# Another order of a period's work in the attention loop of a fused two-layer block, with one more period at its end

## The chip, the cores and the metric

One NeuronCore of a Trainium2 chip runs the whole program. The metric is the device time of one execution in microseconds (us), the median of three runs. The engines are named as in the profile: PE is TensorE, DVE is VectorE, ACT is ScalarE, POOL is GpSimd and SP is SyncE. Each has its own list of instructions, works through it in order, and waits for the others by semaphores.

## What is computed

Two layers on 8 sequences of 256 tokens by 256 channels. The change lies in the first attention layer and in the router of the first mixture-of-experts layer:

```
x = x + tanh(g_xattn[0]) * attention(layernorm(x), ctx)         # 16 heads, 77 context rows
x = x + tanh(g_ffn[0]) * experts(layernorm(x))                  # top-1 of 8 experts, at most 256 tokens each
x = x + tanh(g_xattn[1]) * autocorrelation(layernorm(x), ctx)
x = x + tanh(g_ffn[1]) * quantised_mlp(layernorm(x))

# inside attention:  softmax(Q K^T / 4) V, then the output projection
# inside experts:    logits = layernorm(x) @ wg;  idx = argmax(logits)
#                    position = running count of earlier tokens with the same idx  (over all 2048 tokens, in order)
#                    tokens with a position below 256 go to row idx * 256 + position of a table in HBM
```

## The kernel before

The program is written out by hand, one block per engine. In the attention loop a *batch* is one sequence of 256 tokens, in two tiles of 128. A function `body(r)` is called on each engine for r = 0 to 9 (`for n in range(B + 2)`, lines 580, 895, 1247 and 1530), and one such call is a *period*. Inside a period the engine works on several batches, in a fixed order that the code of `body` gives: `b` is batch r, `n` batch r+1, `n2` batch r+2, `p` batch r-1, and r-2 and r+3 stand written out. A step whose batch doesn't exist is left out, so the first and last periods are shorter.

A batch goes through these steps. DVE takes layer-norm statistics (`norm1`, line 1405), POOL makes the scales (`scales1`, 550) and ACT applies them (`norm1`, 1175). PE transposes (`turn_in`, 728) and projects the queries (`proj`, 741); ACT copies both out (`copy_in`, `copy_proj`). For each tile t PE computes `scores(n, t)` (751), DVE subtracts the maxima (`less_max`, 1408), ACT takes the exponential (`probs`, 1140), DVE sums (`sums`, 1425) and POOL divides (`normalise`, 531). One period later PE transposes the probabilities in six groups of four (`turn(b, t, g)`, 768; group g of tile t), ACT copies each group (`copy_probs`, 1151), PE multiplies by the values (`attend`, 791) and ACT copies (`copy_attended`, 1145). Then PE projects (`project`, 805), DVE adds to the residual and takes new statistics (`residual1`, `norm2`), POOL makes scales (`scales_of`), ACT applies them (`norm2`, 1180). PE transposes that (`turn_router`, 814), ACT copies (`copy_router`, 1187), PE computes the eight logits (`router`, 824). DVE finds the largest (`choose`, 1444), ACT takes the gate's exponentials (`gate`, 1193), PE counts earlier tokens by a product with a triangle of ones (`positions`, 831), DVE turns the count into a row number (`place`, 1470, in two parts: `place(.., True)` reads the count, `place(.., False)` makes the slots), and POOL sends the rows to HBM by two indirect DMAs (`scatter`, 536).

All of this shares eight banks of the accumulator memory: the score transposes, `turn_in` and `proj` take turns in banks 4 and 5, and `turn_router`, `router` and `positions` all use bank 7. So `turn_router` waits until the first step of `place` for the batch before has read bank 7 (line 817), and `proj(n2)` waits for the copy of `turn(b, 1, 1)` (line 745).

After the loop PE runs `kv_freq`, and the experts start when all rows have been scattered; PE's `kv_time` of two units stands in period 8 (`r.n == B`). The instructions of all plain matrix products have line 686 in the trace.

Of the kernel before, what the change touches and what calls it, by code (L numbers as in the profile page):

```python
# [98 lines left out]
def build(nc, a, out):  # L99
    with ExitStack() as ctx:  # L100
# [362 lines left out]
        def _(gp):  # L463
# [102 lines left out]
            def body(r):  # L566
                if r.shift(2).valid:
                    keys(r.shift(2))
                if r.shift(-1).valid:
                    scales_of(r.shift(-1), ln2, rs2, ap2, mv2, vare2, rstd2, nmean2, nmr2)  # L570
                if r.shift(1).valid:
                    values(r.shift(1))
                    normalise(r.shift(1), 0)
                if r.shift(-2).valid:
                    scatter(r.shift(-2))
                if r.shift(3).valid:
                    scales1(r.shift(3))
                if r.shift(1).valid:
                    normalise(r.shift(1), 1)
            for n in range(B + 2):  # L580
                body(Round(0, n, B))
# [102 lines left out]
        def _(pe):  # L684
# [158 lines left out]
            def body(r):  # L843
                b, n, n2, p = r, r.shift(1), r.shift(2), r.shift(-1)
                if n.valid:
                    scores(n, 0)
                if b.valid:
                    turn(b, 0, 0)
                    turn(b, 0, 1)
                if p.valid:  # L850
                    project(p)
                if b.valid:
                    turn(b, 0, 2)
                if n2.valid:
                    turn_in(n2)
                if n.valid:
                    scores(n, 1)
                if b.valid:
                    turn(b, 1, 0)
                    turn(b, 1, 1)  # L860
                if r.shift(-2).valid:
                    positions(r.shift(-2))
                if r.n == B:
                    pe.wait_ge(ld["w1a"], 16)
                    pe.wait_ge(ld["dft"], 16)
                    pe.wait_ge(ms.sem, ms.at(p))
                    kv_time(0)
                    kv_time(1)
                if n2.valid:
                    proj(n2)  # L870
                if b.valid:
                    turn(b, 1, 2)
                if p.valid:
                    turn_router(p)
                if b.valid:
                    attend(b)
                if p.valid:
                    router(p)
# [16 lines left out]
            for n in range(B + 2):  # L895
                body(Round(0, n, B))
# [238 lines left out]
        def _(act):  # L1135
# [63 lines left out]
            def body(r):  # L1199
                b, p, n, n2, n3 = r, r.shift(-1), r.shift(1), r.shift(2), r.shift(3)  # L1200
                if p.valid:
                    copy_attended(p)
                if b.valid:
                    copy_probs(b, 0, 0)
                    copy_probs(b, 0, 1)
                    copy_probs(b, 0, 2)
# [4 lines left out]
                if r.shift(-2).valid:  # L1211
                    gate(r.shift(-2))
# [3 lines left out]
                if p.valid:  # L1216
                    norm2(p)
# [4 lines left out]
                if n.valid:  # L1222
                    probs(n, 1)
                if p.valid:
                    copy_router(p)
                if n3.valid:
                    norm1(n3)
# [19 lines left out]
            for n in range(B + 2):  # L1247
# [142 lines left out]
        def _(dv):  # L1390
# [105 lines left out]
            def body(r):  # L1496
                p, n, pp = r.shift(-1), r.shift(1), r.shift(-2)
                if n.valid:
                    less_max(n, 0)
                if pp.valid:  # L1500
                    choose(pp)
# [6 lines left out]
                if pp.valid:  # L1508
                    place(pp, True)
                    place(pp, False)  # L1510
                if r.shift(3).valid:
                    norm1(r.shift(3))
# [17 lines left out]
            for n in range(B + 2):  # L1530
# [353 lines left out]
```

## Time and profile before

| what | us |
|---|---|
| median of three runs | 488.5 (488.05 to 488.62) |
| the profiled execution's own time | 489.45 |
| its span, first to last instruction | 487.5 |
| PE busy | 410.9 (84%) |
| DVE busy | 269.7 (55%) |
| ACT busy | 203.7 (42%) |
| POOL busy | 213.7 (44%) |
| DMA queues' share, largest | 22.8% |

The attention loop lies from about 38 to 183 us of the span. The busy shares are averages over stages that differ much: in the expert stage (about 193 to 311 us) PE works nearly without a gap, while in the attention loop PE, DVE, ACT and POOL hand small pieces to each other. What a period costs is read from the timeline, where a row's bracket gives the idle time of the engine before an instruction and who ended it. The granted clock of PE has two levels, 1.2 and 2.4 GHz, and is shown as a share of the higher one.

### The profile page before, as it was taken

How to read it: one execution, taken by the hardware profiler on the slowest of the kernel's cores; microseconds unless marked ns; L12 is line 12 of the kernel's file. 1: busy time of each engine (PE TensorE's matmuls, PEld its weight loads, DVE VectorE, ACT ScalarE, POOL GpSimd, SP SyncE). 2: the span in 40 equal slices, each digit the busy share in tenths (PEclk: the TensorE clock that was granted, in tenths of full speed). 3: DMA queues.
4: the chain of work that ended last, by engine and by line, in shares of the span. 5: the costliest groups of instructions: out<-in, count | busy, mean ns of one | idle time of the engine just before them, and what ended most of it. 6: DMA issues, size and time to landing. Idle time of an engine off the chain costs nothing.

```text
span 487.5 us, 6505 instructions
## 1 busy us (share of the span) xinstructions
PE 410.9 (84%) x2128; PEld 309.4 (63%) x2128; DVE 269.7 (55%) x567; ACT 203.7 (42%) x373; POOL 213.7 (44%) x327
## 2 busy tenths in 40 slices
PE   4867997798887758999999999989996999398275
PEld 3646786676675534888888888657764788133132
DVE  1367778977975243543011100258768687459885
ACT  0434655755744421522222221354422345697561
POOL 4228656767646222121111111146775675264153
PEclk9987999999997885999999999989998999699697
DMA  8499800000000002555664520230000000000013
GB/s 270 139 338 388 295 2 14 9 24 23 1 22 25 21 19 77 163 190 186 226 226 153 187 94 31 83 121 1 1 1 1 0 0 1 0 2 1 0 65 108
DMA packets 20105, 42.72 MB, mean 88 GB/s; under 512 B 2359, under 2 KB 14482, under 8 KB 17900
## 3 DMA queue, kind: packets, MB, share of 16 engines
q1 hardware_dynamic: 18188, 37.06, 22.8%
q0 software_dynamic: 1888, 5.30, 3.1%
q8 instruction: 15, 0.25, 0.2%
q14 instruction: 14, 0.11, 0.1%
HBM read 31.56 MB, written 11.14 MB: 88 GB/s over the span
## 4 chain that ended last, share of the span: by engine, by line
PE 52%; DVE 19%; issue 12%; POOL 10%; ACT 5%; DMA 1%; POOLq 0%; DVEq 0%; SPq 0%; ACTq 0%
PE ps L686 40%; PE ps L762 3%; PE ps L725 3%; POOL wbuf L621 3%; POOL rstd L511 2%; PE ps L788 2%; DVE pool L1419 2%; DVE den L1428 2%; DVE mx L1413 2%; DVE mx L1414 1%; DVE wbuf L1644 1%; DVE wbuf L1783 1%; DVE pool L1422 1%; DVE hmaxs L1739 1%; DMA w0b<-in_w 1%
## 5 line engine op out<-in xcount | busy, mean ns | idle before, releaser
L686 PE MATMUL ps<-dspT,wbuf 128*128 128x256 f32 x256 | 57.9, 385 | 0.0
L686 PE MATMUL ps<-wbuf,pool 128*128 128x256 f32 x256 | 56.4, 379 | 0.0
L1263 ACT ACTIVATE pool<-ps,b 128x256 f32<-128x256 f32 x64 | 26.7, 470 | 70.5 <-PE ps L686 70.5
L1173 ACT ACTIVATE xn<-x,nmr,rstd 128x256 f32<-128x256 f32 (+1 forms) x64 | 35.0, 594 | 45.7 <-POOL nmr L513 44.1
L686 PEld LDWEIGHTS ps<-dspT,wbuf 128*128 128x128 f32 x256 | 49.0, 194 | 6.9 <-issue 0.3
L686 PEld LDWEIGHTS ps<-wbuf,pool 128*128 128x128 f32 x256 | 48.6, 190 | 6.6
L1587 DVE TENSOR_TENSOR pool<-ps,b 128x512 f32<-128x512 f32 x8 | 5.5, 692 | 84.8 <-PE ps L686 84.8
L596 POOL DMA_INDIRECT expert_rows_by_token<-pool,eids x16 | 15.7, 980 | 83.1 <-DVE pool L1587 80.7
L534 POOL TENSOR_TENSOR pool<-pool,rden 128x1232 f32<-128x1232 f32 x16 | 36.0, 2251 | 11.4 <-DVE rden L1432 11.3
L506 POOL TENSOR_TENSOR nmean<-zeroc,mv 128x2 f32<-128x2 f32 x32 | 7.0, 220 | 76.9 <-DVE mv L1400 76.9
L1155 ACT COPY pool<-ps 104x512 f32<-104x512 f32 x48 | 26.5, 585 | 23.4 <-PE ps L788 23.4
L1396 DVE BATCH_NORM_STATS2 st<-x 128x6 f32<-128x256 f32 x64 | 24.1, 417 | 17.3 <-DMA x<-in_x 7.6
L762 PE MATMUL ps<-pool 64*128 64x154 f32 (+1 forms) x192 | 27.3, 383 | 4.6 <-DVE pool L1422 4.6
L788 PE MATMUL ps<-ident,pool 128*104 128x128 f32 x192 | 28.9, 290 | 2.1 <-POOL pool L534 1.1
L686 PE MATMUL ps<-w1b,w0b 128*128 128x512 bf16 (+1 forms) x96 | 24.0, 398 | 5.6 <-DVE w1b L1717 3.0
L1413 DVE TENSOR_REDUCE mx<-ps 128x12 f32<-128x924 f32 x16 | 17.4, 1089 | 19.9 <-PE ps L762 19.9
L788 PEld LDWEIGHTS ps<-ident,pool 128*104 128x104 f32 x192 | 24.2, 174 | 6.2 <-issue 2.9
L686 PE MATMUL ps<-pool 104*64 104x256 f32 x192 | 26.4, 432 | 1.2 <-ACT pool L1155 0.8
L762 PEld LDWEIGHTS ps<-pool 64*128 64x128 f32 x192 | 20.8, 195 | 9.9 <-issue 7.3
L511 POOL TENSOR_TENSOR rstd<-vare,mhalf 128x2 f32<-128x2 f32 x32 | 24.4, 764 | 3.7 <-ACT xn L1173 1.3
L1428 DVE TENSOR_REDUCE den<-pool 128x16 f32<-128x1232 f32 x16 | 22.6, 1415 | 4.6 <-ACT pool L1143 4.5
L686 PE MATMUL ps<-pool,wbuf 128*128 128x256 bf16 x96 | 17.5, 320 | 8.1 <-DVE wbuf L1783 8.1
(217 smaller groups left out, 842.4 us busy)
## 6 DMA issues: line engine op xcount, KB each, us to landing
wbuf<-in_w SPq DMA_DIRECT2D x16, 1024.0 KB, 5.0
dispatched<-pool SPq DMA_DIRECT2D x4, 514.0 KB, 9.8
dsp<-dispatched SPq DMA_DIRECT2D x8, 257.0 KB, 5.7
expert_rows_by_token<-pool SPq DMA_DIRECT2D x4, 512.0 KB, 13.6
pool<-expert_rows_by_token SPq DMA_DIRECT2D x8, 256.0 KB, 4.5
out<-x SPq DMA_DIRECT2D x8, 256.0 KB, 2.1
x<-in_x SPq DMA_DIRECT2D x1, 1536.0 KB, 8.7
w0b<-in_w SPq DMA_DIRECT2D x4, 256.0 KB, 6.6
```

The lines of the kernel that those rows point to most:

```text
L511: gp.tensor_tensor(o[:], v[:], mhalf[:], ALU.pow).then_inc(rs.sem, 1)
L534: gp.tensor_tensor(prob[:, u, :, 0:TC], prob[:, u, :, 0:TC], rden[:, u][:, :, None].broadcast_to([P, H, TC]), ALU.mult).then_inc(nz.sem, 1)
L596: gp.indirect_dma_start(out=ytok, out_offset=bass.IndirectOffsetOnAxis(ap=eids[:, bass.ds(r.n * 2 + t, 1)], axis=0), in_=yex[:, r.parity, ...
L686: return pe.matmul(o, l, r, start=(k == 0), stop=(k == n - 1))
L762: ins = pe.matmul(ps[:, bank, at * TC:(at + hi - lo) * TC], qT[rows, r.parity, c, t * P:(t + 1) * P], kbd[rows, r.parity, c, lo:hi, :].rea ...
L788: ins = pe.transpose(ps[0:KR, bank, o * P:(o + 1) * P], heads[:, c::KC], ident[:])
L1155: act.copy(probT[0:KR, g * NH:(g + 1) * NH, t * P:(t + 1) * P], ps[0:KR, 4 + (NG * t + g + t) % 2, :].rearrange("p (c s) -> p c s", s=P)). ...
L1173: act.activation(dst(t), x[:, r.n * 2 + t, :], ACT.Identity, bias=nr[:, t:t + 1], scale=rr[:, t:t + 1]).then_inc(ap.sem, 1)
L1263: act.activation(hid[:, r.parity, f], ps[:, 2 + f // 2, (f % 2) * CAP:(f % 2 + 1) * CAP], ACT.Gelu_apprx_tanh, bias=b1[:, bass.ds(r.n * FK ...
L1396: dv.bn_stats(s[:, t], tile_of(r, t)).then_inc(ln.sem, 1)
L1413: dv.tensor_reduce(mx[:, t, 0:whole * SH].rearrange("p (n h) -> p n h", h=SH), s, AX_X, ALU.max)
L1428: dv.tensor_reduce(den[:, t], prob[:, u, :, 0:TC], AX_X, ALU.add).then_inc(dn.sem, 1)
```

## The change

In every one of the four engines that take part, the steps of `body` are put in another order; no step is added or removed, and none changes inside. On PE `turn_router`, `router` and `positions` are for batch r-2 (`pp`) in one and the same period, where before `turn_router` and `router` were for r-1 and `positions` for r-2. `turn_router` stands between two score transposes, `project` after `turn_in`, `router` before `proj`, and `positions` last. ACT, DVE and POOL follow: on ACT `copy_attended` is now of the batch of the same period and last, `norm1` stands before `copy_probs(b, 1, 0)`, and `gate` and `norm2` after the second `probs`. On DVE `place` is for batch r-3 and stands at the front, its second half behind the first `less_max`; `norm1` comes next, and `choose` stands behind the second `less_max`. On POOL `scatter` is for batch r-3. It and `scales1` stand before the first `normalise`, and `scales_of` behind it. The loop has one period more.

POOL's `body`:

```
@@ -566,18 +566,19 @@
             def body(r):
                 if r.shift(2).valid:
                     keys(r.shift(2))
+                if r.shift(1).valid:
+                    values(r.shift(1))
+                if r.shift(-3).valid:
+                    scatter(r.shift(-3))
+                if r.shift(3).valid:
+                    scales1(r.shift(3))
+                if r.shift(1).valid:
+                    normalise(r.shift(1), 0)
                 if r.shift(-1).valid:
                     scales_of(r.shift(-1), ln2, rs2, ap2, mv2, vare2, rstd2, nmean2, nmr2)
                 if r.shift(1).valid:
-                    values(r.shift(1))
-                    normalise(r.shift(1), 0)
-                if r.shift(-2).valid:
-                    scatter(r.shift(-2))
-                if r.shift(3).valid:
-                    scales1(r.shift(3))
-                if r.shift(1).valid:
                     normalise(r.shift(1), 1)
-            for n in range(B + 2):
+            for n in range(B + 3):
                 body(Round(0, n, B))
             gp.wait_ge(tan.sem, 2)
             gp.wait_ge(ld["bias"], 64)
```

PE's `body`:

```
@@ -841,41 +842,40 @@
                 ins.then_inc(pLOC.sem, 1)
 
             def body(r):
-                b, n, n2, p = r, r.shift(1), r.shift(2), r.shift(-1)
+                b, n, n2, p, pp = r, r.shift(1), r.shift(2), r.shift(-1), r.shift(-2)
                 if n.valid:
                     scores(n, 0)
                 if b.valid:
                     turn(b, 0, 0)
                     turn(b, 0, 1)
-                if p.valid:
-                    project(p)
+                if pp.valid:
+                    turn_router(pp)
                 if b.valid:
                     turn(b, 0, 2)
                 if n2.valid:
                     turn_in(n2)
+                if p.valid:
+                    project(p)
                 if n.valid:
                     scores(n, 1)
                 if b.valid:
                     turn(b, 1, 0)
                     turn(b, 1, 1)
-                if r.shift(-2).valid:
-                    positions(r.shift(-2))
                 if r.n == B:
                     pe.wait_ge(ld["w1a"], 16)
                     pe.wait_ge(ld["dft"], 16)
                     pe.wait_ge(ms.sem, ms.at(p))
                     kv_time(0)
                     kv_time(1)
+                if pp.valid:
+                    router(pp)
                 if n2.valid:
                     proj(n2)
                 if b.valid:
                     turn(b, 1, 2)
-                if p.valid:
-                    turn_router(p)
-                if b.valid:
                     attend(b)
-                if p.valid:
-                    router(p)
+                if pp.valid:
+                    positions(pp)
 
             first, second = Round(0, 0, B), Round(0, 1, B)
             v0()
```

ACT's `body`:

```
@@ -1197,34 +1197,35 @@
                                    accum_out=gsum[:, bass.ds(r.n * 2 + t, 1)]).then_inc(gx.sem, 1)
 
             def body(r):
-                b, p, n, n2, n3 = r, r.shift(-1), r.shift(1), r.shift(2), r.shift(3)
-                if p.valid:
-                    copy_attended(p)
+                b, p, n, n2, n3, pp = r, r.shift(-1), r.shift(1), r.shift(2), r.shift(3), r.shift(-2)
                 if b.valid:
                     copy_probs(b, 0, 0)
                     copy_probs(b, 0, 1)
+                if pp.valid:
+                    copy_router(pp)
+                if b.valid:
                     copy_probs(b, 0, 2)
                 if n2.valid:
                     copy_in(n2)
                 if n.valid:
                     probs(n, 0)
-                if r.shift(-2).valid:
-                    gate(r.shift(-2))
+                if n3.valid:
+                    norm1(n3)
                 if b.valid:
                     copy_probs(b, 1, 0)
                     copy_probs(b, 1, 1)
-                if p.valid:
-                    norm2(p)
                 if n2.valid:
                     copy_proj(n2)
                 if b.valid:
                     copy_probs(b, 1, 2)
                 if n.valid:
                     probs(n, 1)
+                if pp.valid:
+                    gate(pp)
                 if p.valid:
-                    copy_router(p)
-                if n3.valid:
-                    norm1(n3)
+                    norm2(p)
+                if b.valid:
+                    copy_attended(b)
             first, second = Round(0, 0, B), Round(0, 1, B)
             act.wait_ge(consts.sem, CONSTS)
             norm1(first)
```

DVE's `body`:

```
@@ -1494,11 +1495,15 @@
                 assert n == sl.per
 
             def body(r):
-                p, n, pp = r.shift(-1), r.shift(1), r.shift(-2)
+                p, n, pp, p3 = r.shift(-1), r.shift(1), r.shift(-2), r.shift(-3)
+                if p3.valid:
+                    place(p3, True)
                 if n.valid:
                     less_max(n, 0)
-                if pp.valid:
-                    choose(pp)
+                if p3.valid:
+                    place(p3, False)
+                if r.shift(3).valid:
+                    norm1(r.shift(3))
                 if p.valid:
                     residual1(p)
                     norm2(p)
@@ -1506,10 +1511,7 @@
                     sums(n, 0)
                     less_max(n, 1)
                 if pp.valid:
-                    place(pp, True)
-                    place(pp, False)
-                if r.shift(3).valid:
-                    norm1(r.shift(3))
+                    choose(pp)
                 if n.valid:
                     sums(n, 1)
             dv.memset(wnat[TAIL:P, IK - 1, :], 1.0).then_inc(wtail, 1)
```

The loops of PE, ACT and DVE get the same `range(B + 3)` as POOL's in the first hunk.

What that makes of the lists is shown for period 4, on two of the engines. ACT before: L1149 is `copy_attended`, L1155 `copy_probs`, L1162 `copy_in`, L1143 `probs`, L1196 `gate`, L1168 `copy_proj`, L1191 `copy_router`, and L1173 is `norm1` where it writes `xn` and `norm2` where it writes `xn2`.

```order
L1149 COPY pool<-ps 128x512
L1155 COPY pool<-ps 104x4x128 x3
L1162 COPY pool<-ps 128x512
L1143 ACTIVATE pool<-pool 128x16x77
L1196 ACTIVATE gexp,gsum<-ps,ntop 128x8 x2
L1155 COPY pool<-ps 104x4x128 x2
L1173 ACTIVATE xn2<-x,nmr2,rstd2 128x256 x2
L1168 ACTIVATE pool<-ps 128x512
L1155 COPY pool<-ps 104x4x128
L1143 ACTIVATE pool<-pool 128x16x77
L1191 COPY pool<-ps 128x512
L1173 ACTIVATE xn<-x,nmr,rstd 128x256 x2
```

The period ended with `norm1`, behind every copy. ACT after, the same period (`copy_attended` follows as its last row):

```order
L1155 COPY pool<-ps 104x4x128 x2
L1191 COPY pool<-ps 128x512
L1155 COPY pool<-ps 104x4x128
L1162 COPY pool<-ps 128x512
L1143 ACTIVATE pool<-pool 128x16x77
L1173 ACTIVATE xn<-x,nmr,rstd 128x256 x2
L1155 COPY pool<-ps 104x4x128 x2
L1168 ACTIVATE pool<-ps 128x512
L1155 COPY pool<-ps 104x4x128
L1143 ACTIVATE pool<-pool 128x16x77
L1196 ACTIVATE gexp,gsum<-ps,ntop 128x8 x2
L1173 ACTIVATE xn2<-x,nmr2,rstd2 128x256 x2
```

`norm1` moved from the end to the middle, ahead of the copies of the second tile; `gate` and `norm2` moved behind the second `probs`.

POOL before, period 4 from `values` on: L527 is `values`, L534 `normalise`, L541 and L546 `scatter`, and L506 to L513 are the scales, here of `norm1`.

```order
L527 TENSOR_TENSOR pool<-pool,keyrows 104x4x64 x3
L534 TENSOR_TENSOR pool<-pool,rden 128x16x77
L541 COPY xn2<-ids 128x2
L546 DMA dispatched<-xn2,slots 2048x257 x2
L506 TENSOR_TENSOR nmean<-zeroc,mv 128x2
L507 TENSOR_TENSOR vare<-mv,epsc 128x2
L511 TENSOR_TENSOR rstd<-vare,mhalf 128x2
L513 TENSOR_TENSOR nmr<-nmean,rstd 128x2
L534 TENSOR_TENSOR pool<-pool,rden 128x16x77
```

The first `normalise` stood ahead of the scatter. POOL after, period 4 from `keys` (L519) on:

```order
L519 TENSOR_TENSOR pool<-pool,keymask 128x308 x2
L527 TENSOR_TENSOR pool<-pool,keyrows 104x4x64 x3
L541 COPY xn2<-ids 128x2
L546 DMA dispatched<-xn2,slots 2048x257 x2
L506 TENSOR_TENSOR nmean<-zeroc,mv 128x2
L507 TENSOR_TENSOR vare<-mv,epsc 128x2
L511 TENSOR_TENSOR rstd<-vare,mhalf 128x2
L513 TENSOR_TENSOR nmr<-nmean,rstd 128x2
L534 TENSOR_TENSOR pool<-pool,rden 128x16x77
```

The scatter and the scales of `norm1` moved ahead of the first `normalise`; the scales of `norm2`, which stood behind `keys`, follow it now.

## Rows read from the trace of the kernel before

**Rows 1.** The page, 40 equal slices of the span: granted PE clock in tenths.
```profile
PEclk9987999999997885999999999989998999699697
```
**Rows 2.** Timeline (start us, us, engine, line, operation, [idle before <- releaser]): each `scores(n,0)`.
```profile
66.99 1.63 PE L762 MATMUL ps<-pool 64*128 64x308 f32 x12
...
84.15 1.63 PE L762 MATMUL ps<-pool 64*128 64x308 f32 x12
...
101.78 1.63 PE L762 MATMUL ps<-pool 64*128 64x308 f32 x12
...
119.06 1.63 PE L762 MATMUL ps<-pool 64*128 64x308 f32 x12
...
136.34 1.63 PE L762 MATMUL ps<-pool 64*128 64x308 f32 x12
```
**Rows 3.** Timeline of period 4: DVE's first steps, its place, PE behind it.
```profile
103.45 1.12 DVE L1413 TENSOR_REDUCE mx<-ps 128x12 f32<-128x924 f32 x1 [1.76 <-PE ps L762]
...
106.41 0.23 DVE L1449 MAX8 top<-ps 128x8 f32<-128x8 f32 x2
...
114.46 0.16 DVE L1482 TENSOR_TENSOR lm<-ps,mask 128x16 f32<-128x16 f32 x1
...
114.78 0.63 PE L821 MATMUL ps<-ident,xn 128*128 128x128 f32 x4 [0.94 <-DVE lm L1482]
...
115.33 2.81 PE L686 MATMUL ps<-pool 104*64 104x256 f32 x24
```
**Rows 4.** Busy time by stretch: us, PE, PEld, DVE, ACT, POOL, PEclk, DMA, GB/s.
```profile
101.78:119.06 17.28, 14.96 (x110) 11.92 (x109) 14.40 (x38) 10.08 (x20) 12.09 (x19) 1.00 0.05 17
```
**Rows 5.** Timeline of period 4: `proj`, its copy, the last score copy.
```profile
111.43 1.97 PE L686 MATMUL ps<-pool,w0b 128*128 128x256 f32 x8 [0.71 <-ACT pool L1155]
...
113.43 0.60 ACT L1168 ACTIVATE pool<-ps 128x512 f32<-128x512 f32 x1 [0.71 <-PE ps L686]
...
113.92 0.58 ACT L1155 COPY pool<-ps 104x512 f32<-104x512 f32 x1
```
**Rows 6.** Timeline: slots on DVE, scatter and scales on POOL, `norm1` and copies on ACT.
```profile
114.87 0.57 DVE L1486 SCALAR_TENSOR_TENSOR slot<-eidx,pos 128x2 f32<-128x2 f32 x1
...
115.88 0.16 DVE L1493 TENSOR_TENSOR slots<-slot,skip 128x2 uint32<-128x2 f32 x1
...
116.92 1.05 POOL L546 DMA_INDIRECT dispatched<-xn,slots  x1 [1.37 <-DVE slots L1493]
...
119.27 0.21 POOL L506 TENSOR_TENSOR nmean<-zeroc,mv 128x2 f32<-128x2 f32 x1
...
120.79 1.09 ACT L1173 ACTIVATE xn<-x,nmr,rstd 128x256 f32<-128x256 f32 x2 [4.51 <-POOL nmr L513]
...
122.25 1.07 ACT L1155 COPY pool<-ps 104x512 f32<-104x512 f32 x2
```
**Rows 7.** Timeline of period 0: `values(1)` on POOL and `proj(2)` on PE.
```profile
43.18 1.76 POOL L527 TENSOR_TENSOR pool<-pool,keyrows 104x256 f32<-104x256 f32 x3
...
45.41 1.97 PE L686 MATMUL ps<-pool,w0b 128*128 128x256 f32 x8 [0.82 <-ACT pool L1155]
```
**Rows 8.** Timeline of the last periods on PE: `turn_router(5)`, `attend(6)`, `attend(7)`, `kv_time`, `router(7)`.
```profile
149.22 1.09 PE L821 MATMUL ps<-ident,xn 128*128 128x128 f32 x4 [4.44 <-DVE lm L1482]
...
150.23 5.00 PE L686 MATMUL ps<-pool 104*64 104x256 f32 x24
...
164.34 4.50 PE L686 MATMUL ps<-pool 104*64 104x256 f32 x24
...
171.71 3.66 PE L686 MATMUL ps<-w1b,ctxT 128*77 128x256 f32 x16
...
177.93 1.29 PE L686 MATMUL ps<-wg,pool 128*128 128x8 f32 x8 [0.73 <-ACT pool L1191]
```
**Rows 9.** Busy time by stretch, columns as in rows 4: inside PE's 4.44 us wait.
```profile
148.00:149.00 1.00, 0.00 (x0) 0.00 (x0) 1.00 (x3) 0.00 (x0) 1.00 (x1) 0.50 0.00 0
```
**Rows 10.** Timeline of period 4: POOL's multiply that runs beside `place`.
```profile
113.17 2.25 POOL L534 TENSOR_TENSOR pool<-pool,rden 128x1232 f32<-128x1232 f32 x1
```

## What I expect of the change, before seeing it run

> **What bounds the kernel now.** I read the page's slices first, then the timeline of the attention loop, period by period, then its last periods. The slices show where TensorE (PE) does not run at full speed: its clock row reads 9 almost everywhere past the start, but 7, 8, 8 in the three slices between about 146 and 183 us, the end of the attention loop, and 5 right after [rows 1]. The loop itself is a string of periods; I mark each by the start of `scores(n,0)` on PE: 66.99, 84.15, 101.78, 119.06 and 136.34 us [rows 2]. So period 2 takes 17.16 us, period 3 17.63, periods 4 and 5 17.27 and 17.28. I write T for such a start.
>
> In the steady period one ring closes. `scores(n,0)` at 101.78 lets VectorE (DVE) start `less_max(n,0)` at 103.45, 1.67 later, after 1.76 us of idling; from there DVE works without another gap of that size up to `place`, whose first step (`lm`) runs at 114.46; PE's `turn_router` waits 0.94 us for it and starts at 114.78, and then PE has only `attend` (115.33) and `router` in front of the next scores (119.06) [rows 2, 3]. With its short gaps between dependent steps DVE needs 17.27 - 1.76 = 15.5 us a period; PE is busy for 14.96 us of it [rows 4]. Neither engine fills the period; the ring between them does.
>
> **The change part by part.** The new PE list puts `turn_router(pp)` (two batches back, no longer one) between the transposes, and `positions` last; the wait for `lm` is then taken early in the period, where `lm` of the batch three back is already done, since DVE now starts its period with it. That removes the 0.94 us and lets `attend` follow the transposes directly. `positions` at the end waits for DVE's `choose` and ACT's gate, with the next scores queued behind it; `choose` ends about T+14 and the gate a little later, before `attend` does (T+15.2 or more), so I cost that wait at nothing outside the drain. The same edit moves work on three other engines, and there I count again from T.
>
> Ordinary period without the scatter (period 2) or without `norm1` (period 5). Of PE's 14.96 us, `proj` 2.0, one transpose 0.6, `attend` 2.8 and positions 0.2 now stand behind `router(pp)`, so without a wait the router ends at T+9.4 [rows 3 to 5]. `proj` follows; from its start, ScalarE's (ACT) `copy_proj` starts 2.00 later (111.43 to 113.43), `copy_probs(b,1,2)` 0.49 after that and takes 0.58 [rows 5], then 2.8 of `attend` and 0.3 to 0.4 for the hand-over to it, positions and the switch: 6.2 in all. That makes 15.6 us; DVE's own 15.5 says the same, and I take 15.5. Period 2 gives 17.16 - 15.5 = 1.7, period 5 gives 1.8.
>
> Periods 3 and 4: both `scatter(p3)` and `norm1(n3)` are in them, and their new places form a chain. On ACT, `norm1(n3)` now stands ahead of `copy_probs(b,1,0)`; before, it was the last of the period. Its scales come from GpSimd (POOL), where `scales1(n3)` stands behind `scatter(p3)`, and the scatter waits for the slots, which DVE now makes after `less_max(n,0)`. From T: 1.67 to `less_max`, 2.96 for it (103.45 to 106.41), 1.17 for the slots (114.87 to 116.04): T+5.8. Then 3.23 from the slots' end to the start of the scales behind two indirect DMAs (116.04 to 119.27), 1.52 to `norm1` on ACT (119.27 to 120.79) [rows 2, 3, 6]: T+10.55. `norm1` 1.03 and the two copies queued behind it 1.07 [rows 6], 0.15 to PE: `proj` starts at T+12.8 instead of T+9.4, and with the 6.2 the period is 19.0. Queued behind the waiting `norm1` are the three last score copies, `copy_proj`, `probs(n,1)`, the gate, `norm2` and `copy_attended`; PE waits for the first two copies, idle for 3.4 us. Period 3 loses 19.0 - 17.6 = 1.4, period 4 loses 1.7. Slots and indirect DMAs cost the same before; there they lay under `attend` and the next scores.
>
> Period 0 has no scatter, but `norm1(3)` still stands ahead of the copies that `proj(2)` waits for. POOL ends `values` at 43.18 + 1.76 = 44.94, scales 1.52, `norm1` 1.03, copies 1.07, 0.15: `proj(2)` at 48.7 against 45.41 [rows 7]: +3.3, so PE, which waited 0.82 there before, idles for 4.1 us. Period 1 I leave as long as it was (POOL is free early enough there).
>
> Sum up to T of period 6: 3.3 - 1.7 + 1.4 + 1.7 - 1.8 = +2.9, so 139.2 instead of 136.34.
>
> The drain. Before, from 136.34 to `router(7)` at 177.93 it is 41.6 us: `turn_router(5)` waits 4.44 us for `lm`, `attend(6)` starts only at 150.23 and takes 5.00 us, `attend(7)` starts at 164.34 and takes 4.50 [rows 2, 8], against 2.81 in a steady period [rows 3]. After, with the lengths that each step has in the steady period: `attend(6)` needs only the copies and starts at T+10.1, ends at 12.85; positions wait for the gate, which follows DVE's second `less_max` (T+12.4), `probs` 1.13 and the gate 0.6 to 0.7: 14.4. Two transposes, then `turn_router(5)` behind DVE's `choose` and `sums` (15.85), a transpose, `project(6)` 16.85, two transposes, `router`, a transpose: 20.95; its copy 0.9, `attend(7)` 21.85 to 24.6; its copy, `turn_router(6)`, `project(7)` 25.8 to 27.5; `kv_time` 3.66 [rows 8] to 31.2; `router(6)` behind it, `choose(6)`, the gate at 33.7. Here `norm2(7)` on ACT is queued behind that gate although its statistics are ready near 31; it ends at 34.7, `turn_router(7)` 34.8, copy, `router(7)` at T+36.2. Everything after it is the same in both kernels. The drain gives 5.4 us in spite of its extra period, 3.9 of them because the two `attend` run at full clock ((5.00 + 4.50) - 2 x 2.81).
>
> Sum at full clock: +2.9 - 5.4 = -2.5 us.
>
> **The clock of the new stalls.** The change makes three PE stalls of 3.4 to 4.1 us (periods 0, 3, 4); the longest in the steady periods was the 0.94. What such a stall does stands in the drain of before: PE idles 4.44 us, then the granted clock is at half (1.2 of 2.4 GHz), `turn_router` takes 1.09 instead of 0.63 and `attend` 5.00 instead of 2.81 [rows 3, 8, 9]: 2.65 us lost. The spell at `attend(7)` cost 1.7. Behind the new stalls stands `proj`, 2.0 us, which about doubles. So 0 to 2.65 each; I take 1.8, near the 1.7 and the doubled `proj`: three times 1.8 = +5.4. The Trainium skill ("TensorE: Matmul & The Clock Gate", section "What's actually happening") says that the slow level is the default and that activity releases it; it would make these stalls cost as the rows do. By the profile alone they could also stay warm; that is rival A.
>
> Sum: -2.5 + 5.4 = +2.9 us. The profiled run took 489.45 us around its span of 487.5; the median is 488.5. Forecast against the median: **491.4 us**, 0.6% slower. A measurement of this kernel tells about 0.2% (1 us) from no change.
>
> DVE and POOL meet in a smaller way. The step `slot` took 0.57 us at 114.87, to 115.44, and POOL's 2.25 us multiply begun at 113.17 ended at 115.42, while the equally small `slots` after it took 0.16 [rows 6, 10]. The Trainium skill ("SBUF — State Buffer", "Who interferes with whom") says a DVE operation with two inputs in SBUF waits for the whole of a GpSimd operation that reads it; the rows agree. In the new place POOL is in `values` (1.76 us in three steps [rows 7]), so the `slot` of 0.57 that the chain counts is about right there too. If POOL ran late, so that its 2.25 us multiply lay there, it would be rival D.
>
> **The rivals.** A: the clock stays up through the three stalls. Then 488.5 - 2.5 = 486.0, faster. For it: the stalls are 3.4 to 4.1 us, shorter than the 4.44 of the row. Against it: in that row the clock was low before the stall was over. It decides if the spells cost under 0.8 us each. 15%.
> B: the chain of periods 0, 3 and 4 does not close, because `norm1`'s scales are there in time. Then all periods take 15.5: -1.7 - 2.1 - 1.8 - 1.8 - 5.4 = -12.8, 475.7 us. Against it stands the plain order of ACT and POOL. 5%.
> C: the drain is no shorter. PE is sparse there too, so the two `attend` may again run at half clock (+3.9): 495.3 us. 17%.
> D: `slot` behind a multiply in periods 3 and 4, 2 x 2.0 more: 495.5 us. 5%.
>
> **How the numbers follow.** Forecast 58%. With spells of 0 to 2.65 each it spans 486.0 to 494.0; its middle part, and C and D, give the range 486.0 to 495.5; B and the tail lie outside. Faster by over 0.2%: A, B and a little of the forecast, 0.21; within it: 0.12; slower: the rest, 0.67.
>
> **What would show it.** In the profile after: periods near 15.5 us except 3 and 4 near 19 (21 with a spell); `proj` of those periods released by ACT's `copy_probs` 3 us late, and ACT's `norm1` idle before by POOL; granted clock low at about 49, 98 and 120 us; `attend(6)` and `attend(7)` at 2.8 us; `router(7)` about 36 us after the last scores. It is wrong if periods 3 and 4 are as short as 2 and 5, or if no low clock follows the stalls.

## The result and the profile after

The changed kernel takes **490.56 us** (median of 20 runs, 488.61 to 494.33); the kernel before took 488.56 in the 20 runs beside it (487.28 to 490.63). The ratio is 1.0059, 95% interval 1.0036 to 1.0083: slower by 0.6% (the medians alone differ by 2.0 us, 0.4%). The times of the changed kernel form two groups, 11 from 488.6 to 490.7 and 9 from 493.4 to 494.3; the profiled execution (489.63 us, span 487.7) is of the first, and the last experiment shows one of the second.

The starts of `scores(n,0)` give the periods. The timeline of the changed kernel, PE, answers to [rows 2] (51.37, of the kernel before, and 56.14 stand one period earlier):

```profile
51.37 1.63 PE L762 MATMUL ps<-pool 64*128 64x308 f32 x12
```

```profile
56.14 1.63 PE L763 MATMUL ps<-pool 64*128 64x308 f32 x12
...
71.57 1.63 PE L763 MATMUL ps<-pool 64*128 64x308 f32 x12
...
87.21 1.63 PE L763 MATMUL ps<-pool 64*128 64x308 f32 x12
...
108.13 1.63 PE L763 MATMUL ps<-pool 64*128 64x308 f32 x12
...
128.58 1.63 PE L763 MATMUL ps<-pool 64*128 64x308 f32 x12
...
144.06 1.63 PE L763 MATMUL ps<-pool 64*128 64x308 f32 x12
```

| stretch | before | after | difference | forecast, spells included |
|---|---|---|---|---|
| start to period 1 | 51.37 | 56.14 | +4.8 | +3.3 + 1.8 |
| period 1 | 15.62 | 15.43 | -0.2 | 0 |
| period 2 | 17.16 | 15.64 | -1.5 | -1.7 |
| period 3 | 17.63 | 20.92 | +3.3 | +1.4 + 1.8 |
| period 4 | 17.28 | 20.45 | +3.2 | +1.7 + 1.8 |
| period 5 | 17.28 | 15.48 | -1.8 | -1.8 |
| drain, to `router(7)` | 41.59 | 35.18 | -6.4 | -5.4 |
| sum at `router(7)` | 177.93 | 179.24 | +1.3 | +2.9 |

The chain in period 3 (T = 87.21) reads as forecast. Its timeline, all engines, in brackets the idle time before and what ended it:

```profile
88.94 1.12 DVE L1414 TENSOR_REDUCE mx<-ps 128x12 f32<-128x924 f32 x1 [1.25 <-PE ps L763]
...
92.99 0.16 DVE L1494 TENSOR_TENSOR slots<-slot,skip 128x2 uint32<-128x2 f32 x1
...
94.22 1.23 POOL L546 DMA_INDIRECT dispatched<-xn,slots  x1 [1.55 <-issue]
...
96.75 0.21 POOL L506 TENSOR_TENSOR nmean<-zeroc,mv 128x2 f32<-128x2 f32 x1
...
98.27 1.09 ACT L1173 ACTIVATE xn<-x,nmr,rstd 128x256 f32<-128x256 f32 x2 [5.02 <-POOL nmr L513]
99.27 1.05 ACT L1155 COPY pool<-ps 104x512 f32<-104x512 f32 x2
...
100.46 3.51 PE L687 MATMUL ps<-pool,w0b 128*128 128x256 f32 x8 [3.92 <-ACT pool L1155]
...
105.18 2.81 PE L687 MATMUL ps<-pool 104*64 104x256 f32 x24 [0.77 <-issue]
```

Slots end at T+5.9 (forecast 5.8), the scales start at T+9.5 (9.0), `norm1` at T+11.1 (10.55), `proj` at T+13.25 (12.8). The 0.4 us lie between the slots and the scales: 3.60 us here, and 3.24 in period 4, where `proj` starts at T+12.75. `slot` takes 0.65 us here and 0.52 in period 4, so rival D did not come. ACT waits 5.02 us for POOL, and PE waits 3.92 us for the copies queued behind. `proj` then takes 3.51 us instead of 1.97 [rows 5], and the attend is back at 2.81. The granted clock, in stretches of 1 us (columns as in rows 4), falls inside the stall, to the lower of its two levels, and is back before the attend:

```profile
100.00:101.00 1.00, 0.54 (x1) 0.50 (x2) 1.00 (x4) 0.31 (x1) 0.92 (x4) 0.59 0.00 0
102.00:103.00 1.00, 1.00 (x4) 0.82 (x3) 0.33 (x2) 0.00 (x0) 0.00 (x0) 0.50 0.00 0
104.00:105.00 1.00, 0.40 (x4) 0.19 (x2) 0.00 (x0) 1.00 (x3) 0.00 (x0) 1.00 0.00 0
```

Period 4 has the same rows (`proj` 3.54 us after 3.44 of waiting), and period 0 too, without the scatter:

```profile
46.36 1.09 ACT L1173 ACTIVATE xn<-x,nmr,rstd 128x256 f32<-128x256 f32 x2 [2.77 <-POOL nmr L513]
...
48.55 3.34 PE L687 MATMUL ps<-pool,w0b 128*128 128x256 f32 x8 [3.93 <-ACT pool L1155]
```

The drain, PE and ACT, answers to [rows 8]: `attend(6)`, `attend(7)`, `kv_time`, `norm2(7)` on ACT, `router(7)`:

```profile
154.08 2.81 PE L687 MATMUL ps<-pool 104*64 104x256 f32 x24 [0.72 <-issue]
...
165.31 2.81 PE L687 MATMUL ps<-pool 104*64 104x256 f32 x24 [0.72 <-issue]
...
170.88 3.62 PE L687 MATMUL ps<-w1b,ctxT 128*77 128x256 f32 x16
...
176.71 1.08 ACT L1173 ACTIVATE xn<-x,nmr,rstd 128x256 f32<-128x256 f32 x2
...
179.24 1.88 PE L687 MATMUL ps<-wg,pool 128*128 128x8 f32 x8 [0.73 <-ACT pool L1191]
```

Both attends run at full clock, at T+10.0 and T+21.25. In the slices of the page the 7 and the first 8 of the 7, 8, 8 of [rows 1] have become 9; the second 8 is still there, since the low clock that follows the loop begins in that slice (at 178.6 us before, 178.7 now). An 8 stands in the slices of the stalls of periods 0 and 3; the low clock of period 4 falls on two slices, which both read 9 (the first tens of us were low before as well):

```profile
PEclk9987899989999985999999999989999999699697
```

### The profile page after: what moved, and what is told of

Read it like the earlier page. It is cut to its first block, busy times and chain, and to the rows that moved or that the text cites. A ratio compares the mean times of both kernels' runs of the same rounds, so it can differ in the third digit from the quotient of the medians.

```text
span 487.7 us, 6511 instructions
## 1 busy us (share of the span) xinstructions
PE 408.9 (84%) x2128; PEld 311.0 (64%) x2128; DVE 270.1 (55%) x567; ACT 203.5 (42%) x373; POOL 213.7 (44%) x327
## 4 chain that ended last, share of the span: by engine, by line
PE 53%; DVE 14%; POOL 14%; issue 11%; ACT 7%; DMA 1%; POOLq 0%; SPq 0%; DVEq 0%; ACTq 0%
PE ps L687 43%; PE ps L726 3%; POOL rstd L511 3%; POOL wbuf L622 3%; PE ps L763 2%; POOL pool L534 2%; ACT xn L1173 2%; DVE den L1429 1%; PE ps L789 1%; POOL pool L527 1%; DVE pool L1420 1%; ACT pool L1155 1%; POOL pool L519 1%; DVE wbuf L1646 1%; DVE wbuf L1785 1%
## 5 line engine op out<-in xcount | busy, mean ns | idle before, releaser
L687 PE MATMUL ps<-dspT,wbuf 128*128 128x256 f32 x256 | 56.9, 381 | 0.0
L534 POOL TENSOR_TENSOR pool<-pool,rden 128x1232 f32<-128x1232 f32 x16 | 36.0, 2249 | 45.9 <-DVE rden L1433 45.9
L1173 ACT ACTIVATE xn<-x,nmr,rstd 128x256 f32<-128x256 f32 (+1 forms) x64 | 34.9, 594 | 37.1 <-POOL nmr L513 34.2
L1155 ACT COPY pool<-ps 104x512 f32<-104x512 f32 x48 | 26.6, 587 | 22.1 <-PE ps L789 22.0
L687 PE MATMUL ps<-pool,w0b 128*128 128x256 f32 x64 | 20.2, 471 | 12.5 <-ACT pool L1155 12.5
L687 PE MATMUL ps<-pool 104*64 104x256 f32 x192 | 22.5, 382 | 6.1 <-issue 5.3
L546 POOL DMA_INDIRECT dispatched<-xn,slots x16 | 16.3, 1018 | 21.1 <-DVE slots L1494 17.1
```

The lines of the kernel that those rows point to most:

```text
L534: gp.tensor_tensor(prob[:, u, :, 0:TC], prob[:, u, :, 0:TC], rden[:, u][:, :, None].broadcast_to([P, H, TC]), ALU.mult).then_inc(nz.sem, 1)
L546: gp.indirect_dma_start(out=disp, out_offset=bass.IndirectOffsetOnAxis(ap=slots[:, r.parity, t:t + 1], axis=0), in_=xn2[:, r.parity, t, :] ...
L687: return pe.matmul(o, l, r, start=(k == 0), stop=(k == n - 1))
L1155: act.copy(probT[0:KR, g * NH:(g + 1) * NH, t * P:(t + 1) * P], ps[0:KR, 4 + (NG * t + g + t) % 2, :].rearrange("p (c s) -> p c s", s=P)). ...
L1173: act.activation(dst(t), x[:, r.n * 2 + t, :], ACT.Identity, bias=nr[:, t:t + 1], scale=rr[:, t:t + 1]).then_inc(ap.sem, 1)
```

## The experiments

### 1. `norm1` late on ACT: does the chain make the long periods?

ACT's body of the changed kernel, one step moved:

```diff
-                if n3.valid:
-                    norm1(n3)
                 if b.valid:
                     copy_probs(b, 1, 0)
...
                 if pp.valid:
                     gate(pp)
+                if n3.valid:
+                    norm1(n3)
                 if p.valid:
                     norm2(p)
```

> The changed kernel with one step moved: ACT's norm1(n3) stands behind the gate, at the end of the period, and no longer ahead of copy_probs(b,1,0). Theory of the forecast: the chain scores, less_max, slots, scatter, scales, norm1, copies no longer closes, PE's proj starts at about T+9.5 in every period, all periods are near 15.5 us, there is no stall and no low clock at 49, 100 and 120 us, and the time is 4.8 + 5.4 + 5.0 = 15.2 us below the changed kernel's profiled 489.6: about 474.5. Rival: the long periods come from something else that periods 3 and 4 hold (the scatter's load on POOL, or slots and scatter themselves), then they stay above 18.5 us and the time is 485 or more.

Measured: **476.97 us** (473.45 to 478.5), ratio to before 0.972 (0.9691 to 0.9749). Periods 3 to 5 in its timeline:

```profile
82.13 1.63 PE L763 MATMUL ps<-pool 64*128 64x308 f32 x12
...
97.94 1.63 PE L763 MATMUL ps<-pool 64*128 64x308 f32 x12
...
114.39 1.63 PE L763 MATMUL ps<-pool 64*128 64x308 f32 x12
...
129.86 1.63 PE L763 MATMUL ps<-pool 64*128 64x308 f32 x12
```

They are 15.81, 16.45 and 15.47 us. The period 1 begins at 51.39, as before, and no low clock is left between 42 and 164 us. So the place of `norm1` on ACT is the cause of all three stalls, and the scatter by itself makes none. The sum that the prediction gave for rival B, -12.8 us, is what this kernel does: its `router(7)` starts at 165.05, 12.9 before that of the kernel before. The time is 2.5 us above the expected 474.5: two of the six runs took 473.5 and 473.9, the other four 476.9 to 478.5, and the one that was profiled (478.5) has a late spell of low clock of 24 us, which the last section comes back to. The rest of period 4 (16.45, not 15.5) goes with something else, seen in DVE and POOL there:

```profile
102.64 0.52 DVE L1487 SCALAR_TENSOR_TENSOR slot<-eidx,pos 128x2 f32<-128x2 f32 x1
103.19 0.55 DVE L1488 TENSOR_SCALAR keep<-pos 128x2 f32<-128x2 f32 x1
103.78 0.53 DVE L1490 TENSOR_SCALAR skip<-keep 128x2 f32<-128x2 f32 x1
...
102.53 1.76 POOL L527 TENSOR_TENSOR pool<-pool,keyrows 104x256 f32<-104x256 f32 x3
```

Three small DVE steps lie beside the three steps of POOL's `values` (1.76 us in all), and each takes about as long as one of those; in its period 6, when `values` was ending, they took 0.15, 0.17 and 0.17. That is 1.1 us more on DVE, about what the period is too long by, but no run shows that it is the reason: in period 5 the three steps took 0.53, 0.54 and 0.54, and the period is 15.47 us. DVE has no `norm1` there, so it may have had the time to spare.

### 2. Scales ahead of the scatter on POOL: what the scatter's link is worth

POOL's body of the changed kernel, one step moved:

```diff
-                if r.shift(-3).valid:
-                    scatter(r.shift(-3))
                 if r.shift(3).valid:
                     scales1(r.shift(3))
+                if r.shift(-3).valid:
+                    scatter(r.shift(-3))
```

> The changed kernel with one step moved: POOL's scales1(n3) stand ahead of scatter(p3), ACT's order is left as changed. Theory: the scatter is the largest link of the chain. Without it the scales follow DVE's statistics, which end at T+7.3; 1.5 for the scales, 1.1 for norm1, 1.05 for the copies and 0.15 put proj at T+11.1 instead of T+13.0: periods 3 and 4 come to about 17.3 us if PE stays at full speed over the shorter stall of 1.7 us (483), 18.5 if not (485.5). Period 0, which has no scatter, stalls as before with 3.9 us. Rival: ACT's place for norm1 is the whole cost and the scatter none: periods 3 and 4 stay at 20.4 to 20.9 and the time at 489 to 490.

Measured: **482.18 us** (482.0 to 484.18), ratio 0.9863 (0.9842 to 0.9884). Period 3:

```profile
97.70 1.97 PE L687 MATMUL ps<-pool,w0b 128*128 128x256 f32 x8 [1.51 <-ACT pool L1155]
```

`proj` starts at T+10.8 (expected 11.1) and takes 1.97 us: after a wait of 1.5 us (1.9 in period 4) the clock is still full. Periods 3 and 4 are 16.96 and 17.34; period 0 keeps its stall and its spell (4.09 us, then a `proj` of 3.65). The scatter is a link of the chain worth 2.4 us in period 3 (T+13.25 to T+10.8) and 1.5 in period 4 (T+12.75 to T+11.2), and with it goes the spell, another 1.5 us of `proj`.

### 3. Filler in the stalls: what the spells cost

PE's body of the changed kernel, with fillers: matmuls whose result is overwritten by `attend`.

```diff
                 if pp.valid:
                     router(pp)
+                if r.n in (0, 3, 4):
+                    for _ in range(6):
+                        mm(ps[:, 6, 0:TQ], w0[:, 0, 0, 0:P], w0[:, 0, 1], 0, 1)
                 if n2.valid:
                     proj(n2)
```

> The changed kernel with added work: in periods 0, 3 and 4 PE does six more matmuls of 128x128 by 256 columns (about 2.9 us), whose result is not used, right ahead of proj, where it stood idle for 3.4 to 3.9 us. Theory that low clock follows the idle time: proj takes 2.0 us instead of 3.3 to 3.5, the granted clock stays at full at 51, 100 and 120 us, proj starts at the same T+12.8 to 13.2, periods 3 and 4 are 19.3 us, and the time is 3 x 1.5 = 4.5 us below the changed kernel: about 485.1, which prices the three spells and is rival A's number. Rival: the clock falls for another reason (its own rhythm, or the load of other engines): proj still takes 3.4 us or more, and the time stays at 489 to 490.

Measured: **486.64 us** (485.29 to 488.08), ratio 0.9948 (0.9929 to 0.9968). Period 3, and the clock there:

```profile
97.96 1.97 PE L687 MATMUL ps<-pool,w0b 128*128 128x256 f32 x8 [1.05 <-ACT pool L1158]
```

```profile
100.00:101.00 1.00, 0.36 (x4) 0.15 (x2) 0.00 (x0) 1.00 (x3) 0.00 (x0) 1.00 0.00 0
```

`proj` starts no earlier (T+13.05) but runs at full clock, and no spell is left in the loop. Periods 3 and 4 come to 19.18 and 18.89, 1.7 and 1.6 us less than in the changed kernel's profile, and period 0 is 1.6 less: 4.9 us in that profile. By the ratios it is 0.0111 of 488.6, 5.4 us, the three times 1.8 of the prediction; there the longer runs of the changed kernel count too. With the clock up the changed order is faster than the kernel before (-2.5 forecast, 0.52% of 488.6 = -2.5 measured). So the change does not lose by its stalls alone but by the clock that follows them.

### 4. The new order only from period 5 on: the drain alone

The bodies of both kernels are kept; periods 0 to 4 run the old ones:

```diff
+            def body(r):
+                (body_now if r.n >= 5 else body_then)(r)
```

> The kernel before in periods 0 to 4, the changed order from period 5 on (the router's work is skipped once in period 5, since it moves back by one batch there). Theory: the periods before 136 us are those of the kernel before, without new stalls; period 5 gives 1.8 us; the drain from the last scores to router(7) takes about 35.2 to 36.2 us instead of 41.6, with both attends at 2.8 us: together -7.5 us or so, 481. Rival C: the short drain needs what the changed order does earlier, or the clock falls in it as before: the attends take 4.5 to 5 us, drain near 40, time 485 or more.

Measured: **483.22 us** (482.11 to 484.62), ratio 0.9869 (0.985 to 0.9888). The last scores and `router(7)`:

```profile
134.99 1.63 PE L779 MATMUL ps<-pool 64*128 64x308 f32 x12
...
170.59 1.88 PE L703 MATMUL ps<-wg,pool 128*128 128x8 f32 x8 [0.73 <-ACT pool L1246]
```

The drain is 35.60 us, near the changed kernel's 35.18, and both attends take 2.81; period 5 takes 16.32, 1.0 less than before (expected 1.8). The sum, -7.0, compares with -6.4 by the ratio. The drain's gain needs nothing of the earlier periods, and rival C falls here.

### 5. `router(6)` ahead of `kv_time`: the end of the drain

Taken on the kernel of experiment 1, PE's body:

```diff
+                if pp.valid:
+                    router(pp)
                 if r.n == B:
...
                     kv_time(0)
                     kv_time(1)
-                if pp.valid:
-                    router(pp)
```

> The first experiment's kernel (norm1(n3) late on ACT) with one more step moved: in the last period of attention PE does router(6) ahead of the two kv_time and no longer behind them. The forecast's drain has router(6) behind kv_time, choose(6) and the gate behind that, and norm2(7) queued behind the gate on ACT, although its scales are ready (at 160.55 us in the trace of the first experiment, norm2(7) starting at 162.53). Theory: router(6) comes about 3.5 us earlier, the gate no longer holds norm2(7), router(7) starts about 2.0 us earlier (163 instead of 165), and the whole is about 2 us shorter: 471.5 or 475, by the two groups that the first experiment's times form (473.5 and 477). Rival: the drain is held by norm2(7)'s own statistics and scales or by kv_time, then router(7) stays within 0.5 us of 165 and the time is the same.

Measured: **475.25 us** (473.18 to 479.35), ratio 0.9738 (0.9704 to 0.9772).

```profile
155.36 0.95 PE L687 MATMUL ps<-wg,pool 128*128 128x8 f32 x8
156.17 3.66 PE L687 MATMUL ps<-w1b,ctxT 128*77 128x256 f32 x16
...
159.35 1.09 ACT L1173 ACTIVATE xn<-x,nmr,rstd 128x256 f32<-128x256 f32 x2 [0.35 <-POOL nmr L513]
...
161.88 1.06 PE L687 MATMUL ps<-wg,pool 128*128 128x8 f32 x8 [0.73 <-ACT pool L1191]
```

From its last scores at 128.52 the drain is 33.36 us, 1.8 less than the 35.19 of experiment 1 (expected 2.0), and `norm2(7)` now waits for POOL's scales, not for the gate: the last link of the forecast's drain was right. In the whole time the 1.8 us can't be told: the intervals of experiments 1 and 5 overlap, since both kernels scatter over 5 to 6 us.

### 6 and 9. Filler in the drain of the kernel before: clock or order?

Eight fillers ahead of `turn_router(5)` (experiment 6), then five ahead of `turn_router(6)` too (experiment 9):

```diff
+                if r.n in (6, 7):
+                    for _ in range(8 if r.n == 6 else 5):
+                        mm(ps[:, 6, 0:TQ], w0[:, 0, 0, 0:P], w0[:, 0, 1], 0, 1)
                 if p.valid:
                     turn_router(p)
```

> The kernel before with added work: in period 6 PE does eight more matmuls of 128x128 by 256 columns (about 3.9 us), whose result is not used, ahead of turn_router(5), where it stood idle for 4.44 us. It tells how much of the drain's gain (41.6 to 35.2 us) is clock and how much is order. Theory: the clock stays up, turn_router takes 0.6, attend(6) 2.8 instead of 5.0 us, attend(7) perhaps 2.8 instead of 4.5 too: the drain shrinks by 2.6 to 4.3 us and the time is 484.3 to 486.8; the other 2.1 to 3.8 us of the drain's gain are then order. Rival: the clock falls anyway in the drain, then attend(6) stays at 4.5 to 5 us, the time at 489, and all of the gain belongs to the order.

> The kernel before with added work in two places: eight matmuls of 128x128 by 256 columns (3.9 us) ahead of turn_router(5), as in the sixth experiment, and five (2.5 us) ahead of turn_router(6), where PE stood idle for 2.46 us in the trace of that experiment and attend(7) ran at half clock (5.25 us). Theory: the drain's gain of 6.4 us is part clock and part order. With both stalls filled both attends take 2.8 us, and from the last scores to router(7) it is 41.6 - 2.65 (first stall) - 1.7 to 2.4 (second) = 36.5 to 37.3 us; what is left to the changed kernel's 35.2, 1.3 to 2.1 us, is order. Rival: the drain of before hangs on DVE and POOL, what PE saves by the clock it waits for again, and the drain stays above 40 us as with one filler (40.98): then the order makes nearly all of the 6.4.

With one stall filled: 488.55 us, ratio 0.9989 (0.9971 to 1.0008), no gain. The execution that was profiled is one of two longer ones, at 494.53 us (the other eleven took 486.3 to 490.0), so what follows is shown for that execution alone. `attend(6)` takes 2.81 us, but `turn_router(6)` waits 0.8 us longer than before, and `attend(7)` is slower than it was. First `turn_router(6)` of the kernel before, then this run:

```profile
163.75 0.66 PE L821 MATMUL ps<-ident,xn 128*128 128x128 f32 x4 [1.64 <-ACT xn L1173]
```

```profile
148.48 2.81 PE L686 MATMUL ps<-pool 104*64 104x256 f32 x24
...
160.63 1.12 PE L821 MATMUL ps<-ident,xn 128*128 128x128 f32 x4 [2.46 <-ACT xn L1176]
161.68 5.25 PE L686 MATMUL ps<-pool 104*64 104x256 f32 x24
```

The low clock that the filler took from the first stall was there in the second, and the drain was 40.98 us. With both filled: **485.57 us** (484.9 to 487.07), ratio 0.9916 (0.9896 to 0.9936):

```profile
135.28 1.63 PE L762 MATMUL ps<-pool 64*128 64x308 f32 x12
...
148.72 2.81 PE L686 MATMUL ps<-pool 104*64 104x256 f32 x24
...
161.45 2.81 PE L686 MATMUL ps<-pool 104*64 104x256 f32 x24
...
173.37 1.59 PE L686 MATMUL ps<-wg,pool 128*128 128x8 f32 x8 [0.73 <-ACT pool L1194]
```

The drain is 38.09 us. Of the changed kernel's gain of 6.4 us, 3.5 (41.59 to 38.09) are clock, as priced in the old order, and the other 2.9 are order; I had expected 4.3 to 5.1 and 1.3 to 2.1.

### 7, 8, 10 and 11. The changed kernel again: its two groups of times

> The changed kernel as it is, to see a second profile of it, since its times form two groups (488.6 to 490.7 and 493.4 to 494.3). Theory: the loop is the same in both groups (starts of scores within 0.5 us of those of the first profile after allowing for the first start, router(7) within 0.5), and the 4 us arise behind the experts, where a spell of low clock that lasts 10 us near 456 lasts some 23 us in the longer runs, as it does in the longer profiles of the first and fourth experiments. Rival: the longer runs have a fourth spell in the loop or the drain, then router(7) is 2 us or more later.

> The changed kernel as it is, once more, for the same question as the run before it: loop alike and a longer spell of low clock behind 440 us (theory), or a further spell in the loop (rival).

> The changed kernel as it is, a further look for a run of the longer group (493 to 494). Theory: such a run has the loop of the others (router(7) within 0.5 us of them, counted from the last scores) and a low-clock spell of some 23 us instead of 10 behind 440 us. Rival: a further spell in the loop or the drain.

> The changed kernel as it is, the same look once more. Theory: a run of the longer group has the loop of the others and a longer low-clock spell behind 440 us. Rival: a further spell in the loop or the drain.

Three of the four took 488.66, 488.67 and 490.08 us; experiment 11 took 494.37. In the runs 10 and 11, side by side, `proj` and `attend` of period 3, first in the shorter run, then in the longer:

```profile
100.95 3.49 PE L687 MATMUL ps<-pool,w0b 128*128 128x256 f32 x8 [3.74 <-ACT pool L1155]
...
105.65 2.81 PE L687 MATMUL ps<-pool 104*64 104x256 f32 x24 [0.77 <-issue]
```

```profile
99.72 3.75 PE L687 MATMUL ps<-pool,w0b 128*128 128x256 f32 x8 [3.75 <-ACT pool L1155]
...
105.05 4.90 PE L687 MATMUL ps<-pool 104*64 104x256 f32 x24 [0.72 <-issue]
```

The stalls are alike, 3.74 and 3.75 us, but in the longer run the low clock lasts through the attend, some 10 us instead of 3.4, and period 3 takes 23.43 us instead of 20.72. Later, in the last product of the program, the low spell that follows a 5.13 us stall lasts from about 456 to 466 us in the shorter run and to 481 in the longer. One stretch of each (shorter, longer):

```profile
475.00:476.00 1.00, 0.00 (x0) 0.00 (x0) 1.00 (x2) 0.98 (x1) 0.58 (x1) 1.00 0.00 0
```

```profile
475.00:476.00 1.00, 1.00 (x5) 0.36 (x4) 1.00 (x2) 1.00 (x2) 0.66 (x1) 0.50 0.20 65
```

The spans differ by 492.4 - 488.2 = 4.2 us. At `router(7)` the longer run is 1.2 behind (+2.7 in period 3, -0.3 in period 4, -1.2 because it entered the loop earlier), and the other 3.0 come after it. Only 1.0 of them lies in the late spell: ahead of it the longer run is 3.3 behind already, as a row of the product before shows (shorter, longer):

```profile
440.77 1.90 PE L687 MATMUL ps<-w1b,w0b 128*128 128x512 bf16 x8 [1.20 <-DVE pool L1728]
```

```profile
444.06 1.90 PE L687 MATMUL ps<-w1b,w0b 128*128 128x512 bf16 x8 [1.21 <-DVE pool L1728]
```

That product cost 1.1 us of it (the low clock from about 420 us on lasts some 14 us instead of 10), the spell near 377 us 0.5 (some 7 us instead of 3.4), and the first expert product and the product at 323 us 0.5 together. So theory and rival both hold in part: the spell behind 440 us is longer, but so are one in the loop and two others behind it; there is no further spell. That the nine long ones of the 20 runs are of this kind is inferred from their mean granted clock alone (0.905 to 0.909, as the 0.906 of this one; 0.925 to 0.928 in the short ones).

## Why the prediction was right, and where by chance

**The ordinary periods and the chain.** Periods 2 and 5 came to 15.64 and 15.48 (forecast 15.5), and the chain closed in periods 3, 4 and 0, link by link as summed; experiments 1 and 2 take out its ACT link and its scatter link, and the periods shorten as the sum says. Positions at the period's end cost nothing in the steady periods, as assumed. In the loop the largest error of a term is 0.3 us.

**The spells.** Taken at 1.8 each in a range of 0 to 2.65. In the profiled run each cost 1.6 to 1.7 (experiment 3), and in the longer run one cost 4.3 (23.43 against the 19.18 of experiment 3), outside that range. The price of a spell is not one number: it goes by how long the clock stays down, and that differed behind stalls of the same length; what decides it is not shown. Rival A named 486.0 for a clock that stays up, 0.5% under the kernel before; experiment 3, where it does, took 486.64, also 0.5% under.

**The drain.** The mechanism was right, the gain put too small by 1.0 us: the drain took 35.18 instead of 36.2, in small shares from the steps that I rounded up (`attend(7)` at T+21.25, forecast 21.85; `project(7)` at 25.1, forecast 25.8). The split was off: I put 3.9 of the gain on the two attends at full clock; experiment 9 gives 3.5 for the clock, and 2.9, not 1.5, for the order. The profiled run of experiment 6 shows why it can't be read from the attends' rows alone: `turn_router(5)` and `attend(6)` at full clock saved 2.65 us, and the drain became only 0.6 shorter, since `turn_router(6)` waited 0.8 longer and it and `attend(7)` took 1.2 more.

**"Everything after it is the same."** This step failed, in both directions. In the profiled pair the changed kernel is +1.3 at `router(7)`, +1.9 at the first `kv_freq` (the 0.6 more lie in `router(7)` itself, 1.88 us instead of 1.29), +1.0 after the first expert product (7.45 us instead of 8.35, since more of it ran at full clock), +0.75 after 327 us and +0.2 from 400 us on. In the longer run that was traced, what follows `router(7)` adds 3.0, spread over several places. All of these are low-clock spells behind the loop, in steps that the change does not touch but for `router(7)`.

So the forecast of +2.9 us met the ratio (0.59% of 488.6 = 2.9; the medians give 2.0), but no single run shows that sum: the shorter group has its median at 489.43, 0.9 over the kernel before, the longer at 493.74, 5.2 over it. The forecast had the mechanisms of the loop and of the drain right, and its sum at `router(7)`, +2.9, was 1.6 too high there; that the ratio falls on +2.9 after all is luck, since the longer runs, which the forecast did not have, make up for it. (Its own numbers for rival D add up to 495.4, not 495.5.)

## What to carry to other kernels

When a step that waits is moved forward in one engine's queue, write down what stands behind it there and follow its own inputs through every other queue; here one `norm1` ahead of two copies closed a chain over four engines, and moving that step back turned 0.6% slower into 2.8% faster. A stall of several us on PE costs its own length plus the slow work behind it, and the second part varies from run to run, so its range has to be wider than the mean of one profile suggests. Filler work in the stall prices the clock by itself, but fill all stalls of a stretch: with one filled, the next may take the gain.

## What the runs showed of the hardware that I had not expected

- Waits of the same length left different spells: 3.74 and 3.75 us of idle PE in period 3 were followed by about 3.4 us of half clock in one run and about 10 in another; a wait of 1.51 us at the same place was followed by none. The late spell lasted about 10 us in the profiles of before, of the changed kernel and of experiments 2 and 3, and about 24 in those of experiments 1, 4, 5, 6, 9 and 11.
- Small DVE steps were held by POOL's work one by one: `slot`, `keep` and `skip` took 0.52, 0.55 and 0.53 us beside three steps of `values` and 0.15 to 0.17 alone; `slot` took 2.08 us beside a 2.25 us multiply in the drain of the kernel of experiment 1. The Trainium skill ("SBUF — State Buffer", "Who interferes with whom") says that a DVE operation with two inputs in SBUF, like `slot`, contends with a GpSimd operation that reads SBUF, that `tensor_scalar`, like `keep` and `skip`, can contend as well where its operands meet further conditions, and that the one that comes second is blocked for the whole of the other's instruction. The rows of experiment 1 agree, also for `keep` and `skip`, which have one tensor input.
